# Prologue of a gated cross-attention kernel: mask and gate work moved behind the first evacuations, GpSimd's key parts behind the first normalisations

**Profile.** One profiled execution on the slowest core, in us unless ns is written; L12 is line 12 of the kernel. 1 busy time (PEld: TensorE's weight loads), 2 busy tenths in 40 slices (PEclk: granted clock), 3 DMA queues, 4 the chain that ended last, 5 costly groups with the idle time before them and its releaser, 6 DMA issues. The chain is left out here.

```text
span 1413.4 us, 24013 instructions
## 1 busy us (share of the span) xinstructions
PE 1273.7 (90%) x7343; PEld 848.1 (60%) x7343; DVE 1072.9 (76%) x2065; ACT 835.5 (59%) x2708; POOL 733.0 (52%) x856
## 2 busy tenths in 40 slices
PE   4979999999999789897989999999997789999998
PEld 3646666666667467775666676676674544443443
DVE  6579989889889746655668888888867567776867
ACT  3376876866866712113747667668654066665874
POOL 2689999998998735433456546546536100004000
PEclk8999999999999889998999999999996889999999
DMA  9010000000000130000000000000030065557892
GB/s 327 1 32 29 1 0 1 1 1 1 1 0 0 38 107 1 1 8 1 30 1 1 0 1 1 1 1 1 0 111 10 5 256 238 237 231 263 349 360 91
DMA packets 31006, 96.94 MB, mean 69 GB/s; under 512 B 3140, under 2 KB 4292, under 8 KB 26820
## 3 DMA queue, kind: packets, MB, share of 16 engines
q1 hardware_dynamic: 29904, 95.65, 17.8%
q10 hardware_dynamic: 1012, 0.17, 0.1%
HBM read 58.06 MB, written 37.75 MB: 68 GB/s over the span
## 5 line engine op out<-in xcount | busy, mean ns | idle before, releaser
L582 POOL TENSOR_TENSOR soft<-soft,rec 128x512 f32<-128x512 f32 x256 | 266.9, 1043 | 0.0
L713 ACT ACTIVATE soft<-soft,nmax 128x154 f32<-128x154 f32 x512 | 210.2, 413 | 65.9 <-DVE nmax L930 64.8
L713 ACT ACTIVATE soft<-ps,nmax 128x154 f32<-128x154 f32 x512 | 191.9, 393 | 81.7 <-DVE nmax L930 81.1
L580 POOL TENSOR_TENSOR pn_rem<-soft,rec 128x104 f32<-128x104 f32 x256 | 92.5, 361 | 232.7 <-DVE rec L938 231.8
L587 POOL TENSOR_TENSOR soft<-soft,mask_add 128x616 f32<-128x616 f32 x128 | 182.0, 1422 | 17.3 <-DVE soft L919 17.3
L1277 PE MATMUL ps<-ident,soft 128*128 128x128 f32 x1024 | 158.0, 278 | 0.0
L574 POOL TENSOR_TENSOR X<-X,bo_row 128x512 f32<-128x512 f32 (+1 forms) x96 | 121.2, 1282 | 34.6 <-DVE bo_row L865 19.3
L698 ACT ACTIVATE xt_hi<-ps 128x512 fp32r<-128x512 f32 x80 | 46.8, 596 | 138.4 <-PE ps L1161 138.4
L1277 PEld LDWEIGHTS ps<-ident,soft 128*128 128x128 f32 x1024 | 124.2, 145 | 5.2
L930 DVE TENSOR_REDUCE nmax<-ps 128x4 f32<-128x616 f32 x128 | 101.4, 792 | 31.3 <-PE ps L1172 31.2
L1907 PE MATMUL ps<-xq_t,w_t 128*128 (+1 forms) x512 | 119.7, 383 | 1.1 <-ACT xq_t L1642 0.9
(11 more groups left out here) (243 smaller groups left out, 3154.2 us busy)
## 6 DMA issues: line engine op xcount, KB each, us to landing
h_spill<-hx SPq DMA_DIRECT2D x56, 512.0 KB, 2.7
xq_t<-h_spill SPq DMA_DIRECT2D x16, 1024.0 KB, 5.1
raw<-h_spill SPq DMA_DIRECT2D x12, 1024.0 KB, 6.5
out<-X SPq DMA_DIRECT2D x7, 1024.0 KB, 5.8
X<-x_in SPq DMA_DIRECT2D x1, 4096.0 KB, 22.9
raw<-w SPq DMA_DIRECT2D x4, 1024.0 KB, 8.3
pT<-WkT SPq DMA_DIRECT2D x2, 1024.0 KB, 7.8
X<-x_in SPq DMA_DIRECT2D x2, 1024.0 KB, 13.6
```

What stands on the lines that cost most here:

```text
L580: pool.tensor_tensor(pn_rem[:, slot, :].rearrange("p (h k) -> p h k", h=HPG)[:, :, 0:REM], pr[:, slot, :, P:KEYS], r.broadcast_to([P, HPG, ...
L582: pool.tensor_tensor(pr[:, slot, :, 0:P], pr[:, slot, :, 0:P], r.broadcast_to([P, HPG, P]), ALU.mult).then_inc(pn_done, 1)
L713: i = act.activation(pr[:, k % PR_BUFS, h, :], src, ACT.Exp, bias=nmax[:, k % 2, h:h + 1], accum_out=rsum[:, k % PR_BUFS, h:h + 1])
```

**Old kernel.**

| | us |
|---|---|
| median of 3 runs | 1411.26 (1410.59 to 1412.33) |
| the profiled execution | 1415.16 |
| its span | 1413.4 |
| TensorE busy in the span | 1273.7 (90%) |
| VectorE busy | 1072.9 (76%) |
| ScalarE busy | 835.5 (59%) |
| GpSimd busy | 733.0 (52%) |

**Task.**

```python
x = x + tanh(g_xattn[0]) * L0_xattn(layernorm(x), ctx, mask, Wq, bq, Wk, bk, Wv, bv, Wo, bo)
x = x + tanh(g_ffn[0])   * L0_ffn(layernorm(x), W, b, logits, u)      # one of 8 matrices, by argmax
x = x + tanh(g_xattn[1]) * L1_xattn(layernorm(x), ctx, ctx, ...)
x = x + tanh(g_ffn[1])   * L1_ffn(layernorm(x), w1, b1, w2, b2)       # quantised
# L0_xattn: q = (m @ Wq.T + bq) * scale;  k, v = ctx @ Wk.T + bk, ctx @ Wv.T + bv
#   attn = softmax(clip(q @ k.T, -5e4, 5e4) + where(mask == 0, -9e15, mask));  (attn @ v) @ Wo.T + bo
```

**Modification.** The mask row on VectorE, with its wait for the gate, and the gate's tanh on ScalarE move from the end of the key part to behind the four chunk evacuations and the weight quarters 1 to 3. GpSimd waits for all four normalised tiles before its four lower key parts.

```diff
@@ GpSimd @@
             def prologue(l):
                 rstd_of(LN[l])
                 if l == 0:
+                    pool.wait_ge(xn_ready, SUB)
                     for g in range(CH):
                         lower_of_keys(0, g)
                     return
@@ ScalarE @@
                     upper_of_keys(0, g, a0 + g)
                     if g == 1:
                         upper_of_weights(wq_first_in, 16, ((wa_hi[:, :, quarter(0)], first_qo[0][:, :, quarter(0)]),))
-                act.wait_ge(small_in, 112)
-                act.activation(gate[:, :], gate_raw[:, :], ACT.Tanh).then_inc(act_prep, 1)
...
                     if l == 0 and i == CH:
                         upper_of_weights(wq_first_in, 16, [(wa_hi[:, :, quarter(m)], first_qo[0][:, :, quarter(m)])
                                                            for m in range(1, CH)])
+                        act.wait_ge(small_in, 112)
+                        act.activation(gate[:, :], gate_raw[:, :], ACT.Tanh).then_inc(act_prep, 1)
@@ VectorE @@
                 normalised(LN[0], 0, range(SUB))
                 for g in range(2, CH):
                     keys(0, g, a0 + g, work(a0 + g))
-                mask_row()
-                dve.wait_ge(act_prep, 1)
...
                 for i in range(PROLOGUE[l]):
                     if l == 0 and i == CH:
                         lower_of_quarters(1, wa_lo, first_qo[0], wa_hi, range(1, CH))
+                        mask_row()
+                        dve.wait_ge(act_prep, 1)
                     event(l, "XT" if i < CH else "Q", i % CH, work(a0 + i), a0 + i, h0 + i + 1, 0)
```

**Predicted.** No engine full ahead of the first scores, TensorE waiting for VectorE; first query product at 28.2 against 33.95, 5.7 us at best, less 1 for collisions; scores and end 4 to 6 us earlier: 1406.0 us, range 1402.0 to 1409.0.

**After the run.** Run time stayed within half a per cent, down by 0.39%.

The changed kernel took 1406.23 us (median of 6 runs, 1403.35 to 1408.92) against 1411.26 us before (6 runs, 1410.59 to 1412.33): ratio 0.9961, 95% interval 0.9950 to 0.9971, so faster by 0.39%. Timed a second time in the same way, it gave a ratio of 0.9952 (0.9934 to 0.9969). The profiled execution took 1408.92 us, with a span of 1407.1 us against 1413.4.

A forecast was written before the change was run, and what follows sets the result against it.

The forecast's parts named there:

- The two delays it named: Ahead of the first scores: VectorE's normalisations slowed beside GpSimd (4.25 us), and its mask work from 25.19 to 29.1 us.
- The engine that bounds the stretch: Ahead of the first scores: no engine is full; TensorE idles 4.50 us until VectorE's lower half of the first transposed chunk.
- GpSimd holds VectorE back: Four normalisations beside GpSimd's key parts: 4.25 us would become about 2.2, saving 2.0.
- One microsecond taken back for the collisions that the move makes: GpSimd's key parts, now at 21.2 to 27.5 under VectorE's key evacuations and lower halves: 1 us off the 5.7 gained.
- The mask row fits under the first query product and is shorter alone: Mask work moved behind the weight quarters, under the 5.5 us first query product where VectorE otherwise idles, and shorter alone.
- Mask and tanh, named side by side as the reasons of the late half: First chunk's lower half late: VectorE's mask, 25.19 to 29.1 us, and ScalarE's table load and tanh, 26.04 to 27.53.
- What the clock gives back: Granted clock 0.60 to 0.66 in this stretch; less idling could bring full speed earlier, by up to 2.5 us.
- From the prologue to the end: Scores start 4 to 6 us earlier and the end moves with them, since all later stages follow one another.
- The way to the other side: GpSimd parts block VectorE for most of 6.3 us, mask delays second query, clock falls worse: 1413 us; slower 0.03.

**Why the prediction was right.**

The prediction was 1406.0 us (1402.0 to 1409.0) with 0.87 on faster; measured were 1406.23 us against 1411.26. The two delays it named were there and their removal brought the gain. The nearness of the two numbers is in part luck: the first query product was to start 4.7 us earlier (5.7 at best, less 1 for collisions) and started 6.04 earlier, while the medians of this timing differ by 5.0 us, less than the 6.2 of the traces.

**The main cause.** Ahead of the first scores, TensorE waited for VectorE, and VectorE was late for two reasons that the change takes away together. GpSimd's key parts held back the four normalisations (4.25 us, 1.92 once GpSimd waits), and the mask work stood between the key evacuations and the lower halves that free TensorE's banks (3.91 us). The first lower half starts 5.32 us earlier, the first scores 6.17, and the last stores 6.22. Each part alone brings less: with GpSimd's wait alone the first query product came 1.40 us earlier, with mask and gate moved alone 3.28, with both 6.04. The parts make 4.68 together, since under the first the mask row lay beside GpSimd and took 4.84 us instead of 3.91, under the second ScalarE's upper parts became what VectorE waits for (0.67 us), and with neither did the further transposes run at full clock, as they did with both (0.72 us).

**The engine that bounds the stretch.** It was said that no engine is full there and that TensorE is idle for 4.50 us until VectorE's first lower half. Right: that wait fell to 1.33 us, and TensorE's own work wasn't changed.

**GpSimd holds VectorE back.** This was read from the normalisations, whose durations ran from 534 to 1718 ns for one shape, the long ones beside GpSimd. Right: with GpSimd's wait alone the four took 1.92 us, where 2.2 was forecast, against 4.25 before. The section "Who interferes with whom" of the page "SBUF — State Buffer" in the Trainium skill says that VectorE contends with GpSimd in a two-port mode, which a tensor_scalar can enter, and with two SBUF inputs when GpSimd reads SBUF, and that in the two-port modes whoever issues first holds the shared ports for the whole instruction. This case's traces agree on who is caught, though they don't show the mode: the first normalisation, a tensor_scalar, took 1718 ns beside a GpSimd part of 1.5 to 1.8 us; the key evacuations, which read PSUM, took 0.58 to 0.60 us each in the kernel before, the last four with GpSimd idle but for the last 0.2 us, and in the changed one, the last four beside it; and the lower half of weight quarter 0 (two SBUF inputs) took 1.46 us beside GpSimd instead of 0.69. They agree too that the holder keeps the ports to its end: in the changed kernel the quarter, begun at 23.03, ended at 24.49, 0.55 us behind the GpSimd part that ran till 23.94, and the next part took 1.94 us instead of 1.49. On who comes first they are less clear: with mask and gate moved alone the quarter took 0.68 us and GpSimd's part 2.14, though the profile has GpSimd's start 0.11 us earlier.

**One microsecond taken back for the collisions that the move makes.** VectorE did lose about that: 0.77 us in weight quarter 0 (the lower half of the first quarter of the query weights), and 0.17 us in which the key evacuations waited for the last key product. But the term was too large for the path, which led through ScalarE at the same time: its fourth upper key part started at 23.15 and the first upper half of a chunk at 23.77, and a lower half can't start before its upper half is there. Where VectorE stood waiting for ScalarE, with the tanh put back and with mask and gate moved alone, the lower half started 0.61 us behind the upper one; in the two traces of the changed kernel it was 0.65 and 0.81. So the slowed quarter cost the path 0.04 and 0.20 us, and the late evacuations at most 0.17. The evacuations and the lower halves of the chunks, which I had counted among the work that GpSimd slows, kept their 0.59 and 0.64 us.

**The mask row fits under the first query product and is shorter alone.** Right: 29.48 to 31.06 us, where before it ran from 25.19 to 29.10, and the first query's lower half isn't needed before 34.

**Mask and tanh, named side by side as the reasons of the late half.** They aren't equal. With the changed kernel's mask row put back the first query product came 4.81 us later (32.72), with the tanh put back 1.35 (29.26). Before the change the tanh was over at 27.53 us and the mask row at 29.10, so it lay wholly under the mask row. The runs agree: with GpSimd's wait alone, mask row and tanh both early, the product started at 32.55, and with the mask row early and the tanh late at 32.72. A wait that hides under another has no price of its own until that one goes.

**What the clock gives back.** The forecast left up to 2.5 us open for full speed coming earlier, outside its sum. In the profiled execution 0.72 came, in transposes 2 and 3: 1.25 us at a granted clock of 1.00, instead of 1.97 at 0.50. The first query product still ran at 0.50; the clock rose at about 33.4 us, when it was nearly over. In a second trace of the changed kernel the queries too were faster, by another 1.16 us from the first query product to the first scores (7.09 against 8.25). The sum needed the transposes at full clock without saying so: from the first upper half at 24.0 to 24.6 it reached the first query product at 28.2, in 3.6 to 4.2 us. The changed kernel took 4.14, but with mask and gate moved alone, and the transposes at 0.50, it was 4.83. What keeps the clock up there stays open, and the length of the pause ahead does not decide it: after the same 2.67 us without work, transposes 0 and 1 ran at 1.00 to their end in the kernel before, while with mask and gate moved alone the clock fell to 0.50 at 24.4 us, within transpose 0. The 0.72 us are why the first scores moved by 6.17 us, a little above the 4 to 6 forecast.

**From the prologue to the end.** It was said that the end moves with the first scores. Right: at 476, 1056 and 1404 us of the kernel before, the changed one was 6.13, 6.24 and 6.22 us ahead. That it holds to 0.1 us is chance of this pair: in five other traces, of the changed kernel again and of its parts, the last stores were 0.25 to 1.43 us further ahead than the first scores. The medians differ by 5.0 us in the first timing and by 6.5 in the second.

**The way to the other side** (GpSimd's parts block VectorE one by one and the mask delays the second query: 1413 us) came near in one place only: with GpSimd's wait but the mask row left early, GpSimd caught the mask's cast too (1.25 us instead of 0.31), and 0.9 of 2.33 us were lost again. That kernel took 1413.01 us, 0.72 below the kernel before beside it.

**What to carry to other kernels.**

Where the durations of one operation spread threefold for one shape, look at what the neighbouring engine does at the same time; then move that work, but count what it will lie beside in its new place: moved to lie beside the mask row, GpSimd's key parts took back 0.9 of the 2.3 us gained; with the mask row moved too they slowed VectorE by 0.8 us, of which 0.04 to 0.2 reached TensorE, as it was waiting for ScalarE's halves anyway. In a prologue where each stage waits for the one before, put everything that only the softmax or the residual needs behind the operations that free TensorE's banks. Price such moves as a chain of start times, since two waits that end at nearly the same time (mask row and tanh here) have prices that don't add. A gain of 1 to 2 us shows in such start times where medians of a dozen runs hardly show it: 1.40 us at the first query product stood beside a ratio of 0.9989 (0.9979 to 0.9999).

**What the runs showed of the hardware that was not expected.**

TensorE returned to full speed after the idle stretch at a moment that the program doesn't set. The matmuls of the first queries start every 0.43 us at the lower clock (granted 0.50) and every 0.23 at the upper (1.00). Counted from the start of the first query product to the first matmul that starts less than 0.3 us behind the one ahead of it, the full pace came after 5.96 us before the change, 5.89 in the changed kernel, and only 3.36 in the second trace of that same kernel; it was 3.81 with GpSimd's wait alone, 4.19 with mask and gate moved alone, 5.82 with the tanh put back and 5.52 with the mask row put back. At this one place the same program can therefore differ by about 0.7 us in its first scores (36.16 and 35.42, though the second trace started the query product 0.42 later), about half of what GpSimd's wait alone brings.

In these traces, where a VectorE operation reads tells whether GpSimd slows it. With GpSimd idle and beside its key parts (1.5 us each), the forms in which VectorE reads SBUF alone took 0.54 and 1.72 us (normalisation, a tensor_scalar of 128x512), 0.31 and 1.25 (cast, 128x308), 0.32 and 1.50 (tensor_scalar, 128x308), 0.48 and 1.64 (tensor_tensor, 128x308), 0.69 and 1.46 to 1.63 (tensor_tensor, 128x512). The key evacuations and the chunks' lower halves, which take an input from PSUM, kept their 0.59 and 0.64 us. GpSimd can pay instead: where the VectorE operation started 0.11 us behind a key part, the cast in the kernel before and the weight quarter with mask and gate moved alone kept their 0.31 and 0.68 us, and the key part took 1.76 and 2.14 us instead of 1.49. What decides who goes first was not tried.
